# A graph network on one core: column sums of the edge features taken from the product for second moments

## What was changed

An edge block of 128 columns is loaded to a pitch of 129 columns, and the column behind each block holds 1.0, set once by GpSimd. The product of a block with the 129 columns gives its second moments and, in the last column, its column sums over the partitions. VectorE's sums of each load and their buffer go, and so does the wait for them ahead of a reload. The 16 feature sums are made from the 128 column sums by a product with `fold`. The flag for wide windows and the subtraction of the window bases move to right behind the search for the lowest and highest destinations, and the product that makes the per-edge term moves to the start of the node stage.

```diff
--- before.py
+++ after.py
@@ -59,6 +59,7 @@
 BODIES = GROUPS // BODY
 GROUP_COLS = GROUP_EDGES // PAIR
 GRAM_COLS, GRAM_SLOTS = 1024, 4
+GRAM_BLOCKS = GRAM_COLS // P
 GRAM_LOADS = TILES * ED // GRAM_COLS
 GRAM_BODIES = GRAM_LOADS // GRAM_SLOTS
 GRAM_REST = GRAM_LOADS % GRAM_SLOTS
@@ -119,8 +120,7 @@
         ee_w1bd = carve(0, PAIR * D)
         ee_w1f = carve(0, PAIR * D)
         ee_w1high = carve(0, PAIR * D).bitcast(F32R)
-        part = carve(0, GRAM_LOADS * ED).rearrange("p (n c) -> p n c", c=ED)
-        part1 = carve(0, ED)
+        column_sums = carve(0, 1)
         gram1 = carve(0, ED)
         gram = carve(0, P)
         rowvec = carve(0, 3 * D).rearrange("p (k d) -> p k d", k=3)
@@ -140,6 +140,8 @@
         stage_x = carve(1, 4 * CHUNK).rearrange("p (s n) -> p s n", s=4)
         spare = stage_x.rearrange("p s n -> p (s n)")
 
+        taken[1] = STRIDE + NT
+        gram_rows = carve(1, GRAM_SLOTS * GRAM_BLOCKS * (P + 1)).rearrange("p (s b w) -> p s b w", s=GRAM_SLOTS, w=P + 1)
         taken[1] = STRIDE + NT
         near_rows = carve(1, STREAMS * GATHER * D).rearrange("p (s n) -> p s n", s=STREAMS)
         low_match = carve(1, 2 * DENSE * P // 2).bitcast(BF16).rearrange("p (v t n) -> p v t n", v=2, t=DENSE)
@@ -208,7 +210,8 @@
         weights_in, dst_in, groups_in, base_out, base_in = (
             sem(n) for n in ("weights_in", "dst_in", "groups_in", "base_out", "base_in"))
         gram_in = [sem(f"gram_in{s}") for s in range(GRAM_SLOTS)]
-        gram_summed, gram_done = sem("gram_summed"), sem("gram_done")
+        gram_done, ones_set, wide_ready, edge_made = (
+            sem(n) for n in ("gram_done", "ones_set", "wide_ready", "edge_made"))
         base_ready, step, pe_step, cleared = sem("base_ready"), sem("step"), sem("pe_step"), sem("cleared")
         root_ready, spread = sem("root_ready"), sem("spread")
         WEIGHTS = 14 + 7
@@ -217,11 +220,11 @@
             @block.sync
             def _(sp):
                 def load(s, n):
-                    sp.dma_start(rows[:, s, 0:GRAM_COLS],
-                                 a["edges"][:, bass.ds(n * GRAM_COLS, GRAM_COLS)]).then_inc(gram_in[s], 16)
+                    sp.dma_start(gram_rows[:, s, :, 0:P],
+                                 a["edges"][:, bass.ds(n * GRAM_COLS, GRAM_COLS)].rearrange("p (b w) -> p b w", w=P)
+                                 ).then_inc(gram_in[s], 16)
                 def reload(s, i):
                     sp.wait_ge(gram_done, i * GRAM_SLOTS + (s + 1 - GRAM_SLOTS))
-                    sp.wait_ge(gram_summed, i * GRAM_SLOTS + (s + 1 - GRAM_SLOTS))
                     load(s, i * GRAM_SLOTS + s)
 
                 for s in range(GRAM_SLOTS):
@@ -268,6 +271,7 @@
 
             @block.gpsimd
             def _(pool):
+                pool.memset(gram_rows[:, :, :, P:], 1.0).then_inc(ones_set, 1)
                 pool.memset(eps[:], EPS).then_inc(cleared, 1)
                 pool.memset(ones, 1.0).then_inc(cleared, 1)
                 pool.memset(wide[:], 0.0).then_inc(cleared, 1)
@@ -281,27 +285,26 @@
 
                 def gram_slot(n, s, i):
                     pe.wait_ge(gram_in[s], 16 * (i + 1))
-                    for b in range(GRAM_COLS // P):
-                        x = rows[:, s, b * P:(b + 1) * P]
-                        mm = pe.matmul(ps[:, 0, 0:P], x, x, start=(n == 0 and b == 0), stop=True,
-                                       skip_group_check=True)
+                    for b in range(GRAM_BLOCKS):
+                        mm = pe.matmul(ps[:, 0, 0:P + 1], gram_rows[:, s, b, 0:P], gram_rows[:, s, b, :],
+                                       start=(n == 0 and b == 0), stop=True, skip_group_check=True)
                     mm.then_inc(gram_done, 1)
+                pe.wait_ge(ones_set, 1)
                 for s in range(GRAM_SLOTS):
                     gram_slot(s, s, 0)
                 with pe.Fori(1, GRAM_BODIES) as i:
                     for s in range(GRAM_SLOTS):
                         gram_slot(None, s, i)
+                pe.wait_ge(cleared, 2)
+                pe.wait_ge(spread, 3)
+                pe.matmul(ps[:, 6, 0:1], ones, wide[:, 0:1], start=True, stop=False)
+                pe.matmul(ps[:, 6, 0:1], ones, wide[:, 3:4], start=False, stop=True).then_inc(wide_ready, 1)
                 for s in range(GRAM_REST):
                     gram_slot(None, s, GRAM_BODIES)
-                pe.wait_ge(cleared, 2)
                 pe.wait_ge(step, 2)
                 pe.wait_ge(weights_in, 16 * WEIGHTS)
-                pe.matmul(ps[0:1, 1, 0:ED], ones[:, 0:1], part1, start=True, stop=True)
-                pe.matmul(ps[0:ED, 2, 0:1], part1, ones[:, 0:1], start=True, stop=True)
-
-                pe.wait_ge(spread, 3)
-                pe.matmul(ps[:, 2, 8:9], ones, wide[:, 0:1], start=True, stop=False)
-                pe.matmul(ps[:, 2, 8:9], ones, wide[:, 3:4], start=False, stop=True)
+                pe.matmul(ps[0:1, 1, 0:ED], column_sums, fold[:], start=True, stop=True)
+                pe.matmul(ps[0:ED, 2, 0:1], fold[:], column_sums, start=True, stop=True)
                 pe.matmul(ps[:, 3, 0:ED], gram, fold[:], start=True, stop=True).then_inc(pe_step, 1)
                 pe.wait_ge(step, 5)
                 pe.matmul(ps[0:ED, 4, 0:ED], fold[:], gram1, start=True, stop=True)
@@ -314,8 +317,6 @@
                           ).then_inc(pe_step, 1)
                 pe.wait_ge(step, 15)
                 pe.matmul(ps[:, 0, 0:1], ee_shift[0:1, :], ones[0:1, 0:1], start=True, stop=True).then_inc(pe_step, 1)
-                pe.wait_ge(step, 18)
-                pe.matmul(ps[:, 1, 0:1], ee_w2[:], shift_col[:], start=True, stop=True).then_inc(pe_step, 1)
 
             @block.vector
             def _(dve):
@@ -327,14 +328,6 @@
                     ins.then_inc(step, 1)
                     dve.wait_ge(step, steps[0])
 
-
-                def sum_slot(s, i):
-                    dve.wait_ge(gram_in[s], 16 * (i + 1))
-                    dve.tensor_reduce(part[:, bass.ds(i * GRAM_SLOTS + s, 1), :],
-                                      rows[:, s, 0:GRAM_COLS].rearrange("p (n c) -> p c n", c=ED),
-                                      AX_X, ALU.add).then_inc(gram_summed, 1)
-                for s in range(GRAM_SLOTS):
-                    sum_slot(s, 0)
 
                 dve.wait_ge(groups_in, 32)
                 groups = table[0:BASE_ROWS, 1, 0:2 * GROUP_EDGES].bitcast(I32).rearrange("r (two e) -> r two e", two=2)
@@ -361,16 +354,25 @@
                 dve.wait_ge(spread, 2)
                 dve.tensor_reduce(wide[0:BASE_ROWS, 0:1], most[:], AX_X, ALU.max)
                 dve.tensor_reduce(wide[0:HALVES, 3:4], most_mixed[:], AX_X, ALU.max).then_inc(spread, 1)
-                with dve.Fori(1, GRAM_BODIES) as i:
-                    for s in range(GRAM_SLOTS):
-                        sum_slot(s, i)
-                for s in range(GRAM_REST):
-                    sum_slot(s, GRAM_BODIES)
-                dve.wait_ge(gram_summed, GRAM_LOADS)
-                link(dve.tensor_reduce(part1, part.rearrange("p n c -> p c n"), AX_X, ALU.add))
+                dve.wait_ge(wide_ready, 1)
+                dve.tensor_scalar(wide[:, 1:2], ps[:, 6, 0:1], 0.5, None, ALU.is_ge).then_inc(spread, 1)
+                dve.wait_ge(spread, 4)
+                dve.tensor_scalar(wide[:, 2:3], wide[:, 1:2], -1.0, 1.0, ALU.mult, ALU.add).then_inc(spread, 1)
+                dve.tensor_scalar(rounds_i[:], wide[0:1, 1:2], float(ROUNDS_ALL - 1), 1.0, ALU.mult, ALU.add)
+                dve.wait_ge(base_in, 16)
+                dve.wait_ge(spread, 5)
+                for first, last, width in ((DENSE_AT, BASES_KEPT, NARROW), (GROUPS, DENSE_AT, NEAR), (0, GROUPS, WINDOW)):
+                    ins = dve.tensor_scalar(base[:, first:last], base[:, first:last], wide[:, 2:3], float(width),
+                                            ALU.mult, ALU.subtract)
+                ins.then_inc(spread, 1)
+                dve.wait_ge(spread, 6)
+                in_groups = rel[:, 0:TILES].rearrange("p (g t) -> p g t", t=GROUP_TILES)
+                dve.tensor_tensor(in_groups, in_groups,
+                                  base[:, 0:GROUPS].unsqueeze(2).broadcast_to([P, GROUPS, GROUP_TILES]), ALU.subtract)
                 dve.wait_ge(gram_done, GRAM_LOADS)
                 dve.wait_ge(weights_in, 16 * WEIGHTS)
                 link(dve.tensor_tensor(gram, ps[:, 0, 0:P], block_mask, ALU.mult))
+                link(dve.tensor_copy(column_sums, ps[:, 0, P:P + 1]))
                 dve.wait_ge(pe_step, 1)
                 link(dve.tensor_scalar(mean_row[:], ps[0:1, 1, 0:ED], 1.0 / E, None, ALU.mult))
                 link(dve.tensor_scalar(mean_col[:], ps[0:ED, 2, 0:1], 1.0 / E, None, ALU.mult))
@@ -382,7 +384,7 @@
                 link(dve.tensor_tensor(prod[:, 0, :], ps[0:ED, 6, 0:D], ee_w1, ALU.mult))
                 link(dve.tensor_scalar(prod[:, 1, :], ee_w1, mean_col[:, 0:1], None, ALU.mult))
```

(24 more changed lines are left out.)

## The program it belongs to

```python
e = relu(_bn(edge_attr @ ee_w1 + ee_b1, ee_g1, ee_bb1)) @ ee_w2 + ee_b2     # _bn: mean and variance over all edges
h = h + segment_sum(e, dst)
z = h + segment_sum(h[src], dst)
z = relu(_bn(z @ mlp_w1 + mlp_b1, mlp_g1, mlp_bb1))
z = relu(_bn(z @ mlp_w2 + mlp_b2, mlp_g2, mlp_bb2))
x = layernorm(x + z)
```

## Baseline

| | |
|---|---|
| time, median of 3 runs | 2326.51 us (2323.85 to 2327.31) |
| profiled execution | 2326.82 us, span 2324.8 us |
| busy over the span | PE 89%, PEld 70%, DVE 76%, ACT 41%, POOL 72% |
| first stage, to the end of its last instruction | 96.9 us |
| mean granted TensorE clock | 0.945 of full speed |

### Profiler output for the unedited kernel

How to read it: one execution, slowest core, us unless ns; L and a number is a source line. 1 busy time by engine, 2 the same in 40 slices (tenths; PEclk the granted TensorE clock), 3 DMA queues, 4 the chain that set the end, 5 groups by cost and what they waited for, 6 DMA issues and landing times. The chain is left out here.

```text
span 2324.8 us, 55619 instructions
## 1 busy us (share of the span) xinstructions
PE 2059.9 (89%) x15440; PEld 1628.0 (70%) x15440; DVE 1773.5 (76%) x3584; ACT 942.7 (41%) x1653; POOL 1683.8 (72%) x1682
## 2 busy tenths in 40 slices
PE   5699999999966999999999999999999999999573
PEld 5699999999934666666666676667666666666332
DVE  7799999999897776777767777777767677776278
ACT  0022222222263444444444444444444444444176
POOL 3188888888786777777777777777777777777313
PEclk7799999999997999999999999999999999999685
DMA  6433333333261211111111111111111111111115
GB/s 201 135 100 106 102 106 102 108 99 108 88 206 50 55 53 54 54 53 54 53 54 53 54 53 54 54 53 54 53 54 53 54 53 54 54 53 54 29 41 180
DMA packets 86972, 177.25 MB, mean 76 GB/s; under 512 B 36763, under 2 KB 38443, under 8 KB 86629
## 3 DMA queue, kind: packets, MB, share of 16 engines
q1 hardware_dynamic: 45647, 97.33, 13.9%
q0 software_dynamic: 37792, 77.47, 12.1%
q10 hardware_dynamic: 3393, 1.19, 0.2%
HBM read 163.08 MB, written 12.80 MB: 76 GB/s over the span
## 5 line engine op out<-in xcount | busy, mean ns | idle before, releaser
L819 POOL DMA_INDIRECT table<-h_scratch,idx x1181 | 1115.0, 944 | 365.3 <-issue 358.4
L949 DVE TENSOR_TENSOR table<-ps,keys 128x480 bf16<-128x480 f32 x1200 | 766.6, 652 | 54.4 <-PE ps L844 53.5
L909 ACT CAST counts_even<-ps 128x480 bf16<-128x480 f32 x600 | 334.8, 558 | 405.3 <-PE ps L844 404.9
L857 PE MATMUL ps<-table 128*128 128x384 bf16 x2400 | 496.5, 331 | 0.0
L857 PE MATMUL ps<-table,counts_even 128*128 128x384 bf16 x2400 | 494.7, 329 | 0.0
L909 ACT CAST table<-ps 128x480 bf16<-128x480 f32 x600 | 334.9, 558 | 382.2 <-PE ps L844 378.4
L844 PE MATMUL ps<-table 128*128 128x240 bf16 x2400 | 449.8, 270 | 26.4 <-DVE table L949 22.1
L588 PE MATMUL ps<-table 128*128 128x96 f32 x3328 | 415.6, 278 | 0.0
L868 PE MATMUL ps<-table 128*128 128x64 f32 x2362 | 302.8, 280 | 112.4 <-DMA table<-h_scratch,idx 112.4
L868 PEld LDWEIGHTS ps<-table 128*128 128x128 f32 x2362 | 295.3, 198 | 149.3 <-issue 142.1
L588 PEld LDWEIGHTS ps<-table 128*128 128x128 f32 x3328 | 389.6, 193 | 0.0
(11 more groups left out here) (152 smaller groups left out, 1380.7 us busy)
## 6 DMA issues: line engine op xcount, KB each, us to landing
table<-in_edges_t SPq DMA_DIRECT2D x416, 128.0 KB, 2.5
table<-h_scratch,idx POOLq DMA_INDIRECT x1181, 2.5
table<-in_edges SPq DMA_DIRECT2D x26, 512.0 KB, 4.6
table<-in_x_t SPq DMA_DIRECT2D x48, 256.0 KB, 2.8
h_scratch<-table SPq DMA_DIRECT2D x24, 256.0 KB, 2.0
out<-table SPq DMA_DIRECT2D x24, 256.0 KB, 2.0
table<-in_dst_mixed SPq DMA_DIRECT2D x1, 841.5 KB
table<-in_dst_groups SPq DMA_DIRECT2D x1, 832.0 KB
```

What stands on the lines that cost most here:

```text
L819: pool.indirect_dma_start(near_rows[:, u, t * D:(t + 1) * D], None, h_dram, bass.IndirectOffsetOnAxis(ap=idx[:, v, at + t:at + t + 1], axis=0)
L857: mm = pe.matmul(ps[:, PACK_BANKS[v], 0:SPLITS * D], counts[(v * LISTS + c) % 2][:, b, :], h_split[:, j * SPLITS * D:(j + 1) * SPLITS * D] ...
L909: act.copy(counts[(v * LISTS + c) % 2][:, :, 2 * k * NARROW:2 * (k + 1) * NARROW].rearrange("p b (t w) -> p b t w", t=2), ps[:, LIST_BANKS ...
L949: dve.tensor_tensor(match[:, k], ps[:, 0, 0:LIST_COLS].unsqueeze(1).broadcast_to([P, 2, LIST_COLS]), keys[:, v, c, 2 * k:2 * k + 2].unsque ...
```

## On the chip

Run time went down by 0.57%.

| | before | after |
|---|---|---|
| time, median of 4 runs | 2325.53 us (2323.85 to 2327.31) | 2313.05 us (2311.81 to 2314.66) |
| span of the profiled execution | 2324.8 us | 2310.0 us |
| products of the first stage end | 81.02 us | 72.66 us |
| first load of the window stage issued | 100.13 us | 85.51 us |

The ratio is 0.9943, with a 95% interval of 0.9929 to 0.9957: 13.3 us (0.6%) faster, 10 to 16.5 us by the interval. Every execution was in the fast state.

The account below looks back on a forecast made before the run. VectorE's sums were taken to pace the first stage; without them, TensorE or the transfers end last, at 70 us instead of 81. With 5 us net from the tail: 2326.5 - 11 - 5 = 2310 us, range 2301 to 2320.

Parts of the forecast that it names:

- The main cause: First stage: VectorE's sums set the pace and hold buffers; without them loading goes on behind TensorE alone, from 22 us.
- The tail: Behind the products: 0.85 us reduction, base work (93.11 to 96.89) and 1.0 us shift product leave; 5 us net.
- The transfers: First-stage loads become 1,024 packets of 512 bytes each; with other transfers and start, they end at 58 to 73 us.
- The price of a 512-byte packet: First-stage loads: 34 ns on a line through two packet sizes, 25 in proportion; 1.6 to 2.2 us per load.
- reloaded data would be there at 22.23 us: First stage: TensorE's 22 loads run from 22.23 us and would end at 65 us.
- 22 loads would take 1.95 us each: First stage: TensorE's pace of 35.09 / 18 = 1.95 us per load puts the end of 22 loads at 65 us.
- The strongest way to the other side: First-stage packets at 516-byte pitch cost twice 34 ns; products end near 129 us, kernel about 2370 us; slower: chance 0.08.
- The later stages: Stages after the first keep their instructions; only about 1 us returns ahead of the node stage for the per-edge term.

## Review

### Why the prediction was right

The prediction was 2310 us, 16 us faster; measured was 2313.05 us, 12.5 us less than the median before and 13.3 us by the ratio.

**The main cause.** VectorE's column sums held the buffers, and taking them away ends the first stage sooner. The prediction said that a buffer is loaded again only when products and sums are both done with it, that VectorE, held up by the destination lists, takes up its sums again only at 40.24 us, and that TensorE stands still meanwhile. The traces bear this out. Before, VectorE waited for the lists from 12.06 to 18.61 us and searched them to 40.1 us; the queue that issues the reloads waited 42.5 us for VectorE's sums and 13.1 us for TensorE, and TensorE was idle from 32.21 to 45.93 us. With the sums gone and the flag, the bases and the per-edge product left in the tail, the queue waits for TensorE alone (27.1 us), the products end at 72.44 us instead of 81.02, the window stage begins 9.5 us sooner, and the kernel is 7.7 us faster (ratio 0.9967, 0.9955 to 0.9979).

What filled VectorE was the search and the sums together. VectorE did its last 22 sums in 40.85 us, one in 1.86 us, and TensorE, once it had restarted at 45.93 us, did its last 18 loads without a wait in 35.09 us; the two ended together. About 2 us of those 35.09 go back to the stall as well: TensorE restarted at a granted clock of 0.50 (46 to 50 us), and the same 18 loads took 33.07 us at 1.00 in a kernel that is the one after but for loads in contiguous rows of 4 KB and products of 128 columns, without the column sums. Doing the search behind the sums instead was not run; the trace speaks against it, because VectorE was busy for 62.0 of the 63.3 us from 18.61 to 81.94 us, so the search would only have changed places with the sums.

**The tail.** It was predicted that the reduction of 0.85 us, the base work (93.11 to 96.89 us) and the per-edge product (1.0 us) leave the stage, and that a small copy comes in and about 1 us comes back in the node stage, 5 us net. As listed, these terms add up to about 4.5 us. From the last product to the first load of the window stage it was 19.11 us before and is 12.85 us now: 6.3 us less. In the node stage, the way from the first subtraction on the destinations to the first combination changed from 4.50 to 4.49 us, but the subtraction itself now waits for the per-edge term, and of the 16.35 us that the window stage's end was ahead, 0.57 us is gone at the first combination. Net 5.7 us, a little more than forecast: the two products for the flag (0.4 us) had left the tail too and were not in the list.

What the prediction did not say is that the moves live off the sums' removal. Made alone, in the kernel that still had the sums, they gave nothing (ratio 0.9999, 0.9990 to 1.0008): the base work delayed the end of the sums by 3.4 us. Made with the sums gone, they took 5.2 us off the stage, since VectorE then has nothing else to do while TensorE finishes its last two loads.

**The transfers.** This is the term that was mis-sized. The products were put at 70 us, 11 us sooner; they end at 72.66, 8.4 us sooner. The 70 was chosen from a span of 58 to 73 us and not worked out, so that it came within 3 us is judgement and some luck. The price of a 512-byte packet had been put at 34 ns, on a line through two rows. It can now be checked: the queue's share from 0 to 80 us is 79.1% with the pitch and 63.2% in that kernel with 4 KB rows, and the difference, 0.159 x 16 x 80 = 204 us of engine time over 26,624 packets, is 7.6 ns more for each 512 bytes. With 25.6 ns for 512 bytes within a 4 KB packet that makes 33 ns. The price was right. What it did to the order of time was not seen.

Two numbers were carried over from the kernel before. That reloaded data would be there at 22.23 us did not hold: with the pitch it is there at 25.63 us. That 22 loads would take 1.95 us each did not hold either: they take (72.66 - 25.63) / 22 = 2.14 us. With 4 KB rows the marks are 22.87 us and 2.02 us, and the products end at 67.22. The 1.95 us was itself a mix of two clocks. At a granted clock of 1.00 a load takes 1.84 us, 40.5 us for 22. To that come, with 4 KB rows, one wait of 1.94 us and 2.0 us because the first four of these loads run partly at the lower clock (9.34 us for four; 0.61 on average from 22.9 to 28 us). With the pitch the low clock costs 1.7 us (9.04 us for four), the waits are 2.38, 0.38 and 0.92 us between 34 and 43 us and 0.28 us later, and the last 16 loads take 1.89 us each.

So the small packets gave back 5.3 us of the gain, chiefly in the first 43 us, where the first four loads, three lists of 0.8 MB each and the first reloads share the engines. From 0 to 22 us the DMA engines were 99% busy with the pitch and moved 241 GB/s; with 4 KB rows they were 94% busy and moved 281. The queue that issues the loads was also held for long, but that is not why the first reload is late:

```profile
8.95 0.41 SPq L223 DMA_DIRECT2D table<-in_edges  x1
```

is the issue of the first reload in the kernel after, and

```profile
10.74 9.59 SPq L223 DMA_DIRECT2D table<-in_edges  x1
```

is the next one, the one that is held. The first reload went out before that, 0.2 us later than with 4 KB rows (8.73), and took 16.6 us to land where it took 14.1. How much the held issues add to the shorter waits after 34 us was not separated.

The Trainium skill, on the page "DMA: Bandwidth & Descriptors", section "Specifications", gives 512 bytes as the smallest transfer for line rate. The trace agrees only in part: from 5 to 12 us, with the engines full in both kernels, 512-byte packets at a pitch of 516 bytes moved 291 GB/s and 4 KB packets 330 GB/s.

**The strongest way to the other side** was that packets written at a pitch of 516 bytes cost twice the 34 ns, which would have made the kernel slower (2370 us). They cost 33 ns and not 68. Of that, the alignment is a small part: at a pitch of 576 bytes the engine time falls from 79.1% to 72.7%, 3 ns a packet, and the kernel took 2314.37 us, a ratio of 0.9942 to the kernel before, as the change did (0.9943). The same page, section "How a descriptor splits into AXI transactions", says of reads that when a descriptor does not start at a multiple of 256 bytes, its first transaction starts at the boundary below and fetches bytes that are not used. Here it is the start of the writes that changed, of which the section does not speak. At 576 bytes two blocks in eight start at a multiple of 256, counted from the first block, and at 516 one at most. The trace agrees in direction; no run has a pitch with every block so aligned.

**The later stages** were said to keep their time. They do, within 2 us: the profiled executions are 14.62 us apart at the end of the first stage, 16.35 at the end of the window stage and 14.8 at the end of the span.

### What to carry to other kernels

Sum up the work of the engine that holds the buffers, not its share of the span: VectorE was 76% busy overall, but in this stage the reloads waited 42.5 us for it, and one more column in a product that TensorE makes anyway replaced 26 reductions of about 1.8 us. A stall can cost more than its length: behind this one TensorE ran at half clock for some us. Work moved off a tail is free only on an engine with idle time at the place where it lands: the same move shortened the stage by 0.9 us with the sums in place and by 5.2 us without them. When a layout change splits rows into 512-byte pieces, price the packets, and then look at the start of the stage, where several transfers are in flight: there the price shows, and not in the steady part, if an engine is already near its own pace.

### What the runs showed of the hardware

- One issue of a load in 512-byte pieces held the issuing queue for 9.59 us (8.24 at a pitch of 144 columns), while the median was 0.38 us; loads in 4 KB rows never took over 0.71 us. It is the second reload, with five loads and three lists issued ahead of it; the next two issues took 3.15 and 1.58 us. What held them the runs do not show, but only the kernels with 1,024 packets a load have it.
- The same 512-byte packets took 33 ns each at a pitch of 516 bytes, 30 ns at 576, and 512 bytes of a 4 KB packet 26 ns (an estimate from the shares of the queue from 0 to 80 us, lists taken out at the 4 KB price; packets overlap, so this is the time that one takes and not the pace).
- TensorE's pace in fp32 is 1.84 us for 8 products of 128 by 128 at a granted clock of 1.00 (2.4 GHz), within 3% of VectorE's 1.79 to 1.85 us for the sums of the same load. In the kernel before the two engines were nearly even, and the difference between them was made by VectorE's other work.
- A product instruction took 275 ns (mean, 44 to 66 us) with 128 columns and with 129.
- Behind 13.71 us without a product TensorE's granted clock was 0.50 from 46 to 50 us, 0.81 from 50 to 54 and 1.00 from 54 on, with TensorE busy all the while. Behind 10.85 us, in the kernel after, it was 0.61 from 25.6 to 30 us and 1.00 from 30 on.
